# A graph layer on one core: prologue, checks, slots and finishes re-ordered, 44 batches counted and 25 gathered

## The edit

The diff is cut to its core. Two more batches are counted (a superbatch more), two fewer gathered; the gather slots become three; the prologue reads whole rows of 128 destinations and is ordered anew; the checks are cut into steps 4 to 13; a finish depends only on the additions that overlap its tiles; late finishes have buffers of their own for x and a second PSUM bank.

```diff
-    NSB = 16
+    NSB = 17
-    COUNT_BATCHES = 42
+    COUNT_BATCHES = 44
-    XR = 3
+    XR, GR = 2, 3
...
-        ITEM_AT[14 * (g + 1) + 1] = ("g", COUNT_BATCHES + g)
+        ITEM_AT[10 if g == 0 else 6 + (PAIRS - 10) * g // (GATHERS - 1)] = ("g", COUNT_BATCHES + g)
...
     def needed(q):
-        n1 = min(QUADS[q][1] * P, nodes)
-        last = max(i for i in range(FULL + 1) if LOW_STEP * i - LOW_BACK < n1)
-        n = [ITEM_ADD[NUMBER[(kind, i)]] for kind, i in ITEMS if i <= last]
-        return max(n + [SUM_ADD[s] for s in range(NSB) if s * SBN < n1])
+        n0, n1 = QUADS[q][0] * P, min(QUADS[q][1] * P, nodes)
+        n = [ITEM_ADD[NUMBER[(kind, i)]] for kind, i in ITEMS
+             if LOW_STEP * i - LOW_BACK < n1 and HIGH_STEP * i + LOW_BACK + W2 > n0]
+        return max(n + [SUM_ADD[s] for s in range(NSB) if s * SBN < n1 and (s + 1) * SBN > n0])
...
+    FIRST_LATE = len([t for t in FINAL_AT if t <= PAIRS])
+    XL = NQ - FIRST_LATE
...
-        gathered = sb("gathered", [P, 2, JK, 2, P], F16)
+        gathered = sb("gathered", [P, GR, JK, 2, P], F16)
...
+        x_late = counts_all[:, NSB % 2, 0:2 * XL * 4 * P].bitcast(F32).rearrange("p (q t f) -> p q t f", q=XL, t=4)
...
+        def final_bank(n):
+            return cnt[0] if FIRST_LATE <= n < NQ and n % 2 else made
...
-            sp.dma_start(firsts_i[:, 0:FTC - 1], at(dst, 0, [[P, P], [P * P, FTC - 1]]),
-                         allow_slow_non_contiguous=True).then_inc(s_first, 16)
+            sp.dma_start(first_tiles[:, 0:FTC - 1, :], at(dst, 0, [[P, P], [P * P, FTC - 1], [1, P]])).then_inc(s_first, 16)
...
                 sp.dma_start(hx[:, c0:c1, :], node_tiles(x, c0, c1)).then_inc(s_x[c], 16)
+            sp.dma_start(rows_i[0:FULL, :], dst[0:FULL * BATCH].rearrange("(n e) -> n e", e=BATCH)).then_inc(s_dst, 16)
+            sp.dma_start(srcs_i[0:GATHERS, :],
+                         src[COUNTED:FULL * BATCH].rearrange("(n e) -> n e", e=BATCH)).then_inc(s_src, 16)
...
+                    if f + 1 < FIRST_LATE:
+                        load_x(f + 1)
                     store(f)
-                    if f + XR - 1 < NQ:
-                        load_x(f + XR - 1)
                     f += 1
+                if t == PAIRS:
+                    for n in range(FIRST_LATE, NQ):
+                        load_x(n)
...
+            pool.wait_ge(s_tilei, 1)
+            tiles_of_dst = dst[0:FT * P].rearrange("(n e) -> n e", e=P)
+            for c in range(GCH):
+                gather(near[:, c, :], tiles_of_dst, at_tile_i[:, c:c + 1], s_near[c])
             pool.wait_ge(s_dst, 16)
             pool.tensor_copy(rows[0:FULL, :], rows_i[0:FULL, :]).then_inc(s_rowsf, 1)
             pool.wait_ge(s_src, 16)
             pool.tensor_copy(srcs[0:GATHERS, :], srcs_i[0:GATHERS, :]).then_inc(s_srcf, 1)
-            pool.wait_ge(s_tilei, 1)
...
-                if g >= 2:
-                    pool.wait_ge(s_i1, NUMBER[("g", GATH_ORDER[g - 2])] + 1)
+                if g >= GR:
+                    pool.wait_ge(s_i1, NUMBER[("g", GATH_ORDER[g - GR])] + 1)
...
-            act.dma_start(rows_i[0:FULL, :], dst[0:FULL * BATCH].rearrange("(n e) -> n e", e=BATCH)).then_inc(s_dst, 16)
-            act.dma_start(srcs_i[0:GATHERS, :],
-                          src[COUNTED:FULL * BATCH].rearrange("(n e) -> n e", e=BATCH)).then_inc(s_src, 16)
...
             for c in range(CHUNKS):
+                normalize(c)
                 if c + 1 < CHUNKS:
                     deviation(c + 1)
-                normalize(c)
-                if c == 3:
+                high_part(c)
+                if c == 5:
                     copy_rel()
-                if c == 4:
-                    copy_idx()
+            copy_idx()
+            clear(1)
             act.wait_ge(s_lanei, 1)
             nc.scalar.copy(lane_f, win_s).then_inc(s_lanef, 1)
-            clear(1)
-            act.wait_ge(s_keyT, 1)
-            for z, o in enumerate((key, lane)):
-                for a, (c0, c1) in enumerate(((0, 4), (4, GCH))):
-                    nc.scalar.copy(o[:, c0 * P:c1 * P], (turned, half)[z][a][:, 0:(c1 - c0) * P]).then_inc(s_keyc, 1)
+            act.wait_ge(s_laneT, 1)
+            for a, (c0, c1) in enumerate(((0, 4), (4, GCH))):
+                nc.scalar.copy(lane[:, c0 * P:c1 * P], half[a][:, 0:(c1 - c0) * P]).then_inc(s_keyc, 1)
...
             find_tiles()
-            for c in range(CHUNKS + 2):
-                if c < CHUNKS:
-                    statistics(c)
-                if 1 <= c <= CHUNKS:
-                    scales(c - 1)
-                if c == 1:
-                    index_tiles()
...
-                if c >= 2:
-                    low_part(c - 2)
...
+            statistics(0)
+            index_tiles()
+            scales(0)
+            statistics(1)
...
+            for c in range(1, CHUNKS):
+                if c + 1 < CHUNKS:
+                    statistics(c + 1)
+                scales(c)
+                low_part(c - 1)
+                if c == 3:
+                    find_starts()
                 if c == 4:
                     rel_of_rows()
+            low_part(CHUNKS - 1)
+            take_bases()
             make_keys()
+            dve.wait_ge(s_keyT, 1)
+            for a, (c0, c1) in enumerate(((0, 4), (4, GCH))):
+                nc.vector.tensor_copy(key[:, c0 * P:c1 * P], turned[a][:, 0:(c1 - c0) * P]).then_inc(s_keyc, 1)
...
+                if t == 4:
+                    check_spans()
+                if t == 6:
+                    check_spans_least()
+                if t == 8:
+                    check_windows()
+                if t == 9:
+                    check_tail()
+                if 11 <= t <= 13:
+                    check_keys(t - 11)
                 if t == 17:
-                    check_rows()
-                if t == 18:
-                    check_keys()
-                if t == 20:
                     raise_flag()
...
-                    pe.wait_ge(s_fo, n)
+                    pe.wait_ge(s_fo, max([m + 1 for m in range(n) if final_bank(m) is final_bank(n)] + [0]))
...
-                if t == 19:
+                if t == 16:
                     pe.wait_ge(s_wrong, 1)
```

More of the change, by code:

```diff
@@ L79, in build @@
     AGG = max(NWIDE * WIDE, nodes + W2, TILES * P)
-    LOW_STEP, LOW_BACK = 90, 48
+    LOW_STEP, HIGH_STEP, LOW_BACK = 90, 91, 48
     QUADS = [(q, min(q + 4, TILES)) for q in range(0, TILES, 4)]
@@ L142, in build, with ring_turn @@
     FINALS = [FINAL_AT[t] for t in sorted(FINAL_AT)]
+    FIRST_LATE = len([t for t in FINAL_AT if t <= PAIRS])
+    XL = NQ - FIRST_LATE
+    def ring_turn(n):
+        return n if n < FIRST_LATE else n - XL
     TICKS = max(max(FINAL_AT) + 2, max(ITEM_AT) + 3)
@@ L175, in build @@
         zero = sb("zero", [P, 1])
-        lower_i = sb("lower_i", [P, 1], I32)
-        lower = sb("lower", [P, 1])
+        bound_i = sb("bound_i", [P, 2], I32)
+        bound = sb("bound", [P, 2])
         shift_in = sb("shift_in", [P, FULL])
@@ L202, in build @@
         tail_lof = sb("tail_lof", [P, 1])
-        below = sb("below", [P, 1])
+        below = sb("below", [P, 2])
         tail_rel = sb("tail_rel", [P, KK])
-        firsts_i = sb("firsts_i", [P, FTC], I32)
         firsts = sb("firsts", [P, FTC])
@@ L250, in build @@
         later = early[:, 0:FTC * GPAD].rearrange("p (c g) -> p c g", c=FTC)
+        first_tiles = gathered[:, 2, :, :, :].rearrange("p k a f -> p (k a f)")[:, 0:2 * FTC * P].bitcast(I32).rearrange(
+            "p (c e) -> p c e", c=FTC)
         group5_i = gathered[:, 0, :, :, :].rearrange("p k a f -> p (k a f)")[:, 0:2 * GPAD].bitcast(I32)
         group5 = gathered[:, 1, :, :, :].rearrange("p k a f -> p (k a f)")[:, 0:2 * GPAD].bitcast(F32)
+        x_late = counts_all[:, NSB % 2, 0:2 * XL * 4 * P].bitcast(F32).rearrange("p (q t f) -> p q t f", q=XL, t=4)
         gen_rows = edge_rows[:, 1, :, :, :].rearrange("p j k f -> p (j k) f")[:, 0:K, :]
@@ L293, in build @@
         s_keyT = sem("keys_turned")
+        s_laneT = sem("lanes_turned")
         s_keyc = sem("keys_copied")
@@ L321, in build @@
         s_place = sem("place_onehots_ready")
-        s_gath = [sem(f"gathered{s}") for s in range(2)]
+        s_gath = [sem(f"gathered{s}") for s in range(GR)]
         s_i1 = sem("items_summed")
@@ L347, in build, with x_for @@
         s_out = [sem(f"out_stored{s}") for s in range(XR)]
+        s_xl = [sem(f"x_late{s}") for s in range(XL)]
+        s_outl = sem("late_out_stored")
+        def x_for(n):
+            if FIRST_LATE <= n < NQ:
+                return x_late[:, n - FIRST_LATE, :, :], s_xl[n - FIRST_LATE], 16
+            r = ring_turn(n)
+            return x_ring[:, r % XR, :, :], s_xa[r % XR], 16 * (r // XR + 1)
+        def final_bank(n):
+            return cnt[0] if FIRST_LATE <= n < NQ and n % 2 else made
         def node_tiles(a, t0, t1):
@@ L370, in _ @@
             sp.wait_ge(s_pad, 1)
```

(151 more changed lines are left out.)

## The computation

```python
h = relu(layernorm(x))
agg_src  = segment_sum(h[src], dst, 6250)        # 106,250 rows of h
agg_edge = segment_sum(edge_attr, dst, 6250)
x = x + relu(concatenate([h, agg_src, agg_edge], 1) @ W.T + b)
```

## The kernel as it stood

| | us |
|---|---|
| median of 3 runs | 565.19 (564.73 to 568.21) |
| the profiled execution, its own time | 564.15 |
| its span in the trace | 562.0 |
| TensorE busy (matmuls) | 426.1 (76%) |
| VectorE busy | 350.8 (62%) |
| ScalarE busy | 295.6 (53%) |
| GpSimd busy | 370.0 (66%) |
| chain that ended last: GpSimd's gathers (L482) | 51% of the span |

### One profiled run, no edit

How to read it: one execution, slowest core, us unless ns; L and a number is a source line. 1 busy time by engine, 2 the same in 40 slices (tenths; PEclk the granted TensorE clock), 3 DMA queues, 4 the chain that set the end, 5 groups by cost and what they waited for, 6 DMA issues and landing times.

```text
span 562.0 us, 13774 instructions
## 1 busy us (share of the span) xinstructions
PE 426.1 (76%) x5277; PEld 347.9 (62%) x5277; DVE 350.8 (62%) x926; ACT 295.6 (53%) x574; POOL 370.0 (66%) x360
## 2 busy tenths in 40 slices
PE   0130188469999988869698979797799869989963
PEld 0120176248788776758587858685677658867853
DVE  2994356687778775647577648476657636866033
ACT  5577544346666555536465646465556535655100
POOL 3327574437878777777777777777777777777300
PEclk9999989869999999989899989899989979999998
DMA  5935333346676675557567656575656646751033
GB/s 142 289 104 157 87 109 91 85 139 180 195 217 192 188 237 178 165 148 215 160 180 219 186 162 216 168 199 161 215 165 195 164 156 183 235 173 50 13 94 102
DMA packets 75198, 91.53 MB, mean 163 GB/s; under 512 B 8858, under 2 KB 69533, under 8 KB 75134
## 3 DMA queue, kind: packets, MB, share of 16 engines
q1 hardware_dynamic: 62997, 67.21, 39.8%
q0 software_dynamic: 11392, 22.58, 14.4%
q10 hardware_dynamic: 744, 0.85, 0.6%
HBM read 84.21 MB, written 6.40 MB: 161 GB/s over the span
## 4 chain that ended last, share of the span: by engine, by line
POOL 53%; issue 16%; PE 13%; DVE 8%; DMA 5%; ACT 4%; DVEq 1%; POOLq 0%; SPq 0%
POOL gathered L482 51%; PE bank L1054 3%; PE bank L992 2%; DMA firsts_i<-in_dst 2%; POOL counts L482 2%; DMA gathered<-h_dram,idx 2%; PE bank L1083 1%; PE bank L1069 1%; PE bank L1016 1%; PE bank L1070 1%; ACT hx L551 1%; DMA counts<-in_src,start_i 1%; ACT agg L541 1%; PE bank L984 1%; DVE stats L679 1%
## 5 line engine op out<-in xcount | busy, mean ns | idle before, releaser
L482 POOL DMA_INDIRECT gathered<-h_dram,idx x324 | 340.4, 1050 | 122.9 <-issue 102.3
L613 ACT CAST counts<-bank 128x490 f16<-128x490 f32 x384 | 218.5, 573 | 75.6 <-PE bank L1083 66.1
L1054 PE MATMUL bank<-counts,h 128*128 128x240 f16 x1568 | 217.2, 269 | 0.7 <-ACT counts L613 0.7
L1054 PEld LDWEIGHTS bank<-counts,h 128*128 128x128 f16 x1568 | 154.2, 98 | 17.1 <-ACT counts L613 0.9
L1083 PE MATMUL bank<-hot 128*128 128x245 f16 x768 | 151.8, 280 | 10.0 <-ACT counts L613 4.7
L839 DVE TENSOR_TENSOR hot<-key,iota_key 128x980 f16<-128x980 f16 x192 | 127.8, 666 | 41.0 <-PE bank L1083 35.5
L827 DVE TENSOR_TENSOR agg<-agg,bank 128x128 f32 x98 | 28.1, 286 | 110.2 <-PE bank L1044 95.0
L1083 PEld LDWEIGHTS bank<-hot 128*128 128x128 f16 x768 | 66.6, 100 | 39.9 <-issue 23.6
L602 ACT COPY part<-bank 128x128 f32<-128x128 f32 x98 | 26.1, 266 | 120.0 <-PE bank L1016 64.6
L839 DVE TENSOR_TENSOR hot<-lane,iota_lane 128x512 f16<-128x512 f16 x192 | 80.8, 421 | 0.0
L1016 PE MATMUL bank<-edge_rows,onehot 128*32 128x128 f32 x1662 | 63.4, 286 | 0.7 <-issue 0.7
(11 more groups left out here) (132 smaller groups left out, 268.6 us busy)
## 6 DMA issues: line engine op xcount, KB each, us to landing
edge_rows<-in_edge_attr SPq DMA_DIRECT2D x69, 768.0 KB
gathered<-h_dram,idx POOLq DMA_INDIRECT x324
x_ring<-in_x SPq DMA_DIRECT2D x12, 256.0 KB, 3.3
result<-x_ring SPq DMA_DIRECT2D x12, 256.0 KB, 2.3
hx<-in_x SPq DMA_DIRECT2D x6, 448.0 KB, 6.8
h_dram<-h SPq DMA_DIRECT2D x6, 448.0 KB
counts<-in_dst ACTq DMA_DIRECT2D x1, 414.0 KB
hx<-in_x SPq DMA_DIRECT2D x1, 384.0 KB
```

What stands on the lines that cost most here:

```text
L482: pool.indirect_dma_start(out=dest, out_offset=None, in_=table, in_offset=bass.IndirectOffsetOnAxis(ap=index, axis=0)).then_inc(done, 16)
L613: nc.scalar.copy(counts[s % 2][:, :, 2 * GN * n:2 * GN * (n + 1)], cnt[t % 2][:, 0:2 * KEYW].rearrange("p (n a) -> p a n", a=TILES)).then_ ...
L1054: last = nc.tensor.matmul(sums[s % 2][:, 0:SBN], h16[:, n // 2, n % 2, :], counts[s % 2][:, n // 2, :], start=(n == 0), stop=(n == SUMS - 1))
```

## Measured

The edit saved 10.7% of the run time.

| | before | after |
|---|---|---|
| median, us | 564.96 (562.84 to 568.21, 4 runs) | 504.52 (503.73 to 505.76, 4 runs) |
| ratio, 95% interval | | 0.8928 (0.8881 to 0.8975) |
| profiled execution, its span | 564.15, 562.0 | 503.73, 501.9 |

First TensorE's waits of after, whole span, longest total first. The product of gathered rows, which waited 36.5 us for its rows, is not among them.

A forecast was written before the change was run, and what follows sets the result against it. TensorE's counting and GpSimd's late gathers were taken to hold the middle in turn, afterwards TensorE alone. 565 - 13 - 11 - 5 - 16 + 8 = 528 us, plus 3 for new waits: 531 us, range 519 to 547.

The forecast's parts named there:

- The middle, 36 us of waiting less 23 us of counting, so 13 us gained, and 8 given back by the moved finishes: Long middle: nearly all 36 us of TensorE's waiting for gathers goes, 23 us of counting comes; finishes moved in cost 8.
- The price of 23 us: Middle: 24 more steps of counting on TensorE, priced as (217.2 + 151.8) / 384 x 24 = 23 us more.
- The moved finishes: Four or five finishes move from the end into the loop, costing TensorE about 2 us each, 8 us back.
- The third slot helps: Middle: a third gather slot, fewer gathers and an even spread remove nearly all 36 us of waiting; no size of its own.
- 3 us added for new waits: Added to the sum of 528 us for waits that appear once TensorE is the only limit.
- The prologue, 11 us gained: Prologue chain: first load from 11.3 us to about 5, and a 5.4 us clearing pass comes earlier; about 11 us go.
- The checks, 5 us: First steps: checks with passes of up to 1.66 us are spread over several steps, 5 us gained; VectorE keeps the work.
- The end, 16 us: End: of seven serial finishes, 3.57 us each, two or three stay late and overlap on two banks; about 16 us less.
- The other side, 580 us, if TensorE does not recover its waits: Counting's 23 us and finishes' 8 paid in full, prologue gain hidden: 565 - 16 + 23 + 8 = 580; slower by over 1%: 0.03.

## Review

### Why the prediction missed, in size and not in direction

The main cause of the 60 us: in the kernel before, TensorE came to each gathered batch before GpSimd had it, stood idle, and behind seven of 13 waits went on at a lower clock. With these waits alone taken away (GpSimd fetched half of each batch's rows, TensorE ran the same matmuls), the kernel before took 515.4 us instead of 566.4, so they cost 51 us, and the change removes them. In the stages, these 50.4 us pay in the middle for 21.6 us of added work, with 1.7 us less idle time besides; prologue, first steps and end gave the other 29.6 us. For the waits, two parts of the change are needed together. GpSimd's gathers, 1.36 us each, take 16 us a batch; the old places called for one every 14 steps, some 13 us of TensorE (348.2 us of work without waits over 365 steps). The new places spread the batches over the whole loop, and the new split leaves 300 gathers instead of 324 to it. The split alone made the kernel before 15 us slower (585.6 against 570.6), the changed kernel with the old places took 542.6 us, with the old split 527.4 us, and with both 504.5.

Point by point:

- *The middle, 36 us of waiting less 23 us of counting, so 13 us gained, and 8 given back by the moved finishes.* This is the step that failed. It measured 30.6 us gained, where the terms make 5. The waits went, as forecast. But two terms were mis-sized, the waits and the counting. First, the clock was left out: with the waits taken away and the same 4,696 matmuls, idle time fell by 36.2 us and busy time by 14.2 more, at a granted clock of 0.99 instead of 0.95. It could have been read before: behind a wait of 4.27 us, five matmuls took 1.20 us instead of 0.68. The Trainium skill, "TensorE: Matmul & The Clock Gate", section "HAM oscillation — how this bites in real kernels", describes this pattern, where a wait for a DMA lets the array fall to half rate, so that the next stretch starts slow; the trace agrees behind seven of the 13 waits, with a mean clock of 0.60 in the 3.6 us behind this one, while the clock was 1.00 behind the other six. Second, the counting cost about 16 us of busy time and not 23. That is the busy time of the middle in the changed kernel with the old finish conditions, 364.3 us, less that of the kernel before without its waits, 348.2; the two differ in more than the split, so it is an estimate, but the trace of after gives the same: 98 more matmuls of the sums at 0.105 us (49 in 5.13) and 48 more of the groups at 0.11 (two in 0.22) are 15.6 us. The price of 23 us had been taken from the groups' busy times, which hold the slow stretches and overlap one another: four of them in the kernel before (217.2, 151.8, 63.4 and 41.4) already add up to 473.8, where TensorE was busy for 426.1. The moved finishes were sized about right: three cost 5.5 us (364.3 to 369.8), 1.8 us each against the 2 assumed. The balance in TensorE's terms is 44.6 - 6.7 = 38 us less idle, less 16.1 + 5.5 - 14.2 = 7.4 us more work.
- *The third slot helps.* It does not: with two slots the kernel took 505.6 us, against 504.5.
- *3 us added for new waits.* In the middle, all time without TensorE's work is 6.7 us, less than the 8.4 that were left in the kernel before without its waits for gathers.
- *The prologue, 11 us gained.* It gave 1.7. The parts came as forecast: the first load took 5.4 us instead of 11.3 (the forecast of 5 had no row behind it), and the clearing pass left the chain. With 42 batches counted the changed kernel starts its first count at 60.7 us, 9.9 earlier than before. The split takes 8.2 of these back, as 44 batches need a seventh column of group starts: one more gather in the first round, two in the second, and wider passes on VectorE behind them; the last of the gathers was issued 4.6 us later, and landed 5.0 us after its issue instead of 2.5. In the kernel before the same split delayed the first count by only 3.3 us, so part of the 8.2 comes from the new order around it, and no run took that apart. The prediction charged the split to the loop only.
- *The checks, 5 us.* The first steps lost 10.8 us. In the kernel before, TensorE stood 10.9 us for the checks in one piece, and that wait is gone, with TensorE's work in these steps the same (30.1 and 29.9 us). The forecast went by VectorE's passes and not by this wait. No run undid the checks' spreading alone, so what the new order around them adds stays open.
- *The end, 16 us.* It measured 17.1. That three finishes stay late was forecast. But the new conditions are worth 2 to 6 us of the whole time, net of what they cost in the loop: with the old conditions and the two banks, the end takes 28.6 us against 38.6 before and 21.6 after. About 10 us of it went without the new conditions.
- *The other side, 580 us, if TensorE does not recover its waits.* It did not come about, yet the split alone, where they stay, took 585.6 us.

So the direction was right, and that the waits go and TensorE alone sets the middle; the third slot had no part in it. The size failed on the term for the waits, 36 us where 50 were to be had, on the price of counting, 23 us for 16, and on the checks, 5 us for 10.8. A prologue cost of the split, which was left out, hid part of this.

### What to carry to other kernels

Where an engine that fetches and one that computes run beside each other, compare their time per batch with the distance at which batches are called: here, moving work between the engines gained nothing until the places moved too. Price a TensorE wait by idle time and by the slower matmuls behind it, which a timeline around a single wait shows. When more work is given to a loop, follow also what the set-up must prepare for it, as one more superbatch delayed the first count by 8 us in the changed kernel and by 3 in the kernel before.

### What was not expected of the hardware

- Seven of the 13 waits for gathers, 2.1 to 4.6 us long, lowered TensorE's granted clock afterwards: 0.60 on average over 3.6 us behind a wait of 4.27 us. Their length alone does not tell which: behind 2.73 us the next 4 us ran at 0.57, behind 3.41 us at 1.00. The 13 waits (36.5 us) cost 14 us beside their idle time.
- A matmul that is added to a busy TensorE costs less than its mean duration: the sums' matmuls are listed with 265 ns each, and 49 in a row take 5.13 us, 105 ns each.
- Reading whole rows of 128 numbers (384 KB) landed in 5.4 us, where reading only the first number of each row took 11.3 us.
